# Reordering the second step of an attention batch and giving expert weights a second raw buffer

## The edit

In the step d = 1 of a batch TensorE turns the normalised rows of batch b - 2 (`turn(pay[u], x2_ps)`) after the values product instead of before it, and turns the attention output (`turn_o(0, ...)`) after the turned maxima instead of before them. ScalarE does the exponentials and the rounding of queries and keys ahead of the second normalisation, and copies the attention output ahead of the turned rows. At the end of step d = 0 VectorE splits the compressed rows (`split_c`) ahead of the statistics of the second normalisation. The raw weights get a second buffer, which is a view of the weights' own last block, so the last batch has only one. Two parts are now rounded in step d = 0, one in d = 1, none in d = 2 and one in d = 3. The split of the second of the two parts stands in d = 1 after the first maxima.

```diff
-        wraw = sb("wraw", [128, 2, D], F32)
+        last_part = ws[:, E - 1, DC - 1, :, :, :, :].rearrange("p w d s n -> p (w d s n)")
+        wraw = [sb("wraw", [128, 2, D], F32)[:, :, :],
+                last_part[:, 0:4 * D].bitcast(F32).rearrange("p (w d) -> p w d", w=2)]
+        PARTS = ((0, 1), (2,), (), (3,))
...
# SyncE
-                    if not (isinstance(b, int) and b == 0 and d == 0):
-                        sp.wait_ge(w_low, NG * b + d)
+                    own_buffer = isinstance(b, int) and b == LAST
+                    u = 0 if own_buffer else d % 2
+                    if not (isinstance(b, int) and b == 0 and d < 2):
+                        sp.wait_ge(w_low, NG * b + d - (not own_buffer))
...
                     load_part(b, 1)
+                    load_part(b, 2)
                     residual(b - 1)
-                    load_part(b, 2)
                     load_part(b, 3)
...
# ScalarE
-                        if d == 1 and back2:
-                            ln2(b - 2, u, before < 4)
...
                             round_qk(n + 3, (d + 3) % NG)
+                        if d == 1 and back2:
+                            ln2(b - 2, u, before < 4)
...
+                        if back1 or d > 0:
+                            copy_o(n - 1, (d - 1) % NG, u)
                         if d == 1 and back2:
                             copy_turned(x2_ps, b - 2, x2t, x2_turned)
-                        if back1 or d > 0:
-                            copy_o(n - 1, (d - 1) % NG, u)
...
-                        if not (last and d == 3):
-                            round_w(b, d)
+                        for part in PARTS[d]:
+                            round_w(b, part)
...
# VectorE
                             maxima(n + 2, 0)
+                        if d == 1:
+                            split_w(b, 1)
...
+                        if d == 0 and not last:
+                            split_c(b + 1)
                         if d == 0 and back2:
                             ln2_stats()
-                        if d == 0 and not last:
-                            split_c(b + 1)
...
-                        if not (last and d == 3):
-                            split_w(b, d)
+                        for part in PARTS[d]:
+                            if part != 1:
+                                split_w(b, part)
...
# TensorE
-                        if d == 1 and back2:
-
-                            if last:
-                                pe.wait_ge(v_ready, B)
-                            pe.wait_ge(x2_ready, b - 1)
-                            turn(pay[u], x2_ps)
...
                             values(n - 1, (d - 1) % NG)
+                        if d == 1 and back2:
+
+                            if last:
+                                pe.wait_ge(v_ready, B)
+                            pe.wait_ge(x2_ready, b - 1)
+                            turn(pay[u], x2_ps)
...
-                        if d == 1 and back1:
-                            pe.wait_ge(o_read, NG * b)
-                            if back2:
-                                pe.wait_ge(x2_turned, b - 1)
-                            else:
-                                pe.wait_ge(c_split, b + 2)
-                            turn_o(0, 1 - u)
...
                             turn_max(n + 1, (d + 1) % NG)
+                        if d == 1 and back1:
+                            pe.wait_ge(o_read, NG * b)
+                            if back2:
+                                pe.wait_ge(x2_turned, b - 1)
+                            else:
+                                pe.wait_ge(c_split, b + 2)
+                            turn_o(0, 1 - u)
                         pe.wait_ge(exp_done, 2 * n + 1)
                         scores_t(n, d, 1)
```

More of the change, by code:

```diff
@@ L436, in attention @@
         ln_loaded, res_loaded, scattered = sem("ln_loaded"), sem("res_loaded"), sem("scattered")
-        wraw = sb("wraw", [128, 2, D], F32)
-        w_loaded, w_high, w_low = sem("w_loaded"), sem("w_high"), sem("w_low")
+        last_part = ws[:, E - 1, DC - 1, :, :, :, :].rearrange("p w d s n -> p (w d s n)")
+        wraw = [sb("wraw", [128, 2, D], F32)[:, :, :],
+                last_part[:, 0:4 * D].bitcast(F32).rearrange("p (w d) -> p w d", w=2)]
+        w_loaded = [sem(f"w_loaded{u}") for u in range(2)]
+        w_high, w_low = sem("w_high"), sem("w_low")
         w1_rows = w1.rearrange("e (c p) f -> (e c) p f", p=128)
@@ L609, in load_part @@
                 def load_part(b, d):
-                    if not (isinstance(b, int) and b == 0 and d == 0):
-                        sp.wait_ge(w_low, NG * b + d)
[L613 to L616, removed]
+                    own_buffer = isinstance(b, int) and b == LAST
+                    u = 0 if own_buffer else d % 2
+                    if not (isinstance(b, int) and b == 0 and d < 2):
+                        sp.wait_ge(w_low, NG * b + d - (not own_buffer))
+                    sp.dma_start(wraw[u][:, 0, :], w1_rows[bass.ds(b, 1), :, d * D:(d + 1) * D]
+                                 .rearrange("o p f -> (o p) f")).then_inc(w_loaded[u], 16)
+                    sp.dma_start(wraw[u][:, 1, :], w2_rows[bass.ds(NG * b + d, 1), :, :]
+                                 .rearrange("o p f -> (o p) f")).then_inc(w_loaded[u], 16)
                 def batch(b):
@@ L664, in round_w @@
                 def round_w(b, d):
-                    n = NG * b + d
-                    act.wait_ge(w_loaded, 32 * n + 32)
-                    act.copy(w_part(b, d, 0), wraw[:, :, :]).then_inc(w_high, 1)
+                    own_buffer = isinstance(b, int) and b == LAST
+                    u = 0 if own_buffer else d % 2
+                    act.wait_ge(w_loaded[u], 64 * b + 32 * (d if own_buffer else d // 2) + 32)
+                    act.copy(w_part(b, d, 0), wraw[u]).then_inc(w_high, 1)
                 def exps(n, g, q):
@@ L804, in _ @@
                 copy_o(NG * B - 1, NG - 1, LAST % 2)
-                round_w(LAST, NG - 1)
                 ln2(LAST - 1, (LAST - 1) % 2)
@@ L869, in split_w @@
                     dve.wait_ge(w_high, NG * b + d + 1)
-                    dve.tensor_tensor(w_part(b, d, 1), wraw[:, :, :], w_part(b, d, 0),
+                    u = 0 if isinstance(b, int) and b == LAST else d % 2
+                    dve.tensor_tensor(w_part(b, d, 1), wraw[u], w_part(b, d, 0),
                                       ALU.subtract).then_inc(w_low, 1)
@@ L1096, in _ @@
                 norm_o(LAST, 1, BQ)
-                split_w(LAST, NG - 1)
                 logits(LAST - 1)
```

## What the kernel has to compute

```
h = tok(x)                                   # 16 x 250 x 256
c_q, c_kv = ln(h) @ W_dq, ln(h) @ W_dkv      # compressed rows, width 64
Q, K, V = c_q @ W_uq, c_kv @ W_uk, c_kv @ W_uv
attn = softmax(causal(Q K^T / 4)); h = h + (attn V) @ W_o
logits = ln(h) @ router_w + router_b         # top 2 of 8, gates
h = h + sum over e of gate_e * (gelu(ln(h) @ w1[e] + b1[e]) @ w2[e] + b2[e])
```

## Where the time went without the edit

| | |
|---|---|
| median of three runs | 1015.02 us |
| profiled execution, and its span | 1016.59 us, 1014.7 us |
| TensorE busy (matmul) | 929.0 us, 92% |
| VectorE busy | 653.0 us, 64% |
| ScalarE busy | 530.0 us, 52% |
| GpSimd busy | 242.9 us, 24% |

### Its profile

How to read it: one execution, slowest core, us unless ns; L and a number is a source line. 1 busy time by engine, 2 the same in 40 slices (tenths; PEclk the granted TensorE clock), 3 DMA queues, 4 the chain that set the end, 5 groups by cost and what they waited for, 6 DMA issues and landing times. The chain is left out here.

```text
span 1014.7 us, 28191 instructions
## 1 busy us (share of the span) xinstructions
PE 929.0 (92%) x9079; PEld 776.3 (77%) x9080; DVE 653.0 (64%) x1810; ACT 530.0 (52%) x1058; POOL 242.9 (24%) x291
## 2 busy tenths in 40 slices
PE   2999799999998999999998779999999999999996
PEld 2787567777776777777776678889899899889875
DVE  4222677888888888888886545555555555555543
ACT  1232578888787878788876404233233333323331
POOL 4000000022222211122222331233223223224322
PEclk9899799999999999999997879999999999999999
DMA  4122111232223222322232242223223323322310
GB/s 89 54 66 74 32 53 52 74 86 79 90 85 94 82 75 70 92 81 79 82 90 75 73 130 74 48 39 58 47 43 59 48 43 58 49 43 46 45 28 2
DMA packets 70189, 65.56 MB, mean 65 GB/s; under 512 B 19772, under 2 KB 63734, under 8 KB 70006
## 3 DMA queue, kind: packets, MB, share of 16 engines
q1 hardware_dynamic: 51286, 47.30, 17.0%
q0 software_dynamic: 18272, 16.98, 9.7%
q10 hardware_dynamic: 576, 0.56, 0.2%
HBM read 37.87 MB, written 27.73 MB: 65 GB/s over the span
## 5 line engine op out<-in xcount | busy, mean ns | idle before, releaser
L1575 ACT ACTIVATE hg<-ps,b1s 128x256 f32<-128x256 f32 (+1 forms) x312 | 115.5, 452 | 261.6 <-PE ps L1734 261.6
L1734 PE MATMUL ps<-xs,ws 128*128 128x256 bf16 (+1 forms) x1872 | 199.4, 263 | 2.6 <-issue 1.9
L1734 PEld LDWEIGHTS ps<-xs,ws 128*128 x1872 | 171.5, 98 | 26.4 <-issue 4.7
L1749 PE MATMUL ps<-ws,hs 128*128 x1680 | 189.7, 273 | 0.0
L1749 PEld LDWEIGHTS ps<-ws,hs 128*128 128x128 bf16 x1680 | 163.8, 98 | 19.3 <-issue 0.3
L821 POOL TENSOR_TENSOR rstd<-var_e,minus_half 125x2 f32<-125x2 f32 x33 | 25.6, 776 | 439.9 <-DVE var_e L931 439.8
L1691 POOL DMA_INDIRECT out<-yt,target x70 | 113.9, 1628 | 48.1 <-issue 48.1
L671 ACT ACTIVATE p<-ps 125x752 f32<-125x752 f32 x128 | 102.1, 797 | 19.3 <-PE ps L1220 17.8
L1625 DVE CAST hs<-hg 128x1024 bf16<-128x1024 f32 (+1 forms) x78 | 49.9, 640 | 83.4 <-ACT hg L1575 83.1
L687 ACT ACTIVATE qs<-ps 2x500 fp32r<-2x500 f32 x128 | 74.0, 578 | 31.9 <-PE ps L1252 30.1
L1627 DVE TENSOR_TENSOR hs<-hg,hs 128x1024 bf16<-128x1024 f32 (+1 forms) x78 | 87.1, 1116 | 2.7
(11 more groups left out here) (220 smaller groups left out, 1582.7 us busy)
## 6 DMA issues: line engine op xcount, KB each, us to landing
wraw<-in_L_ffn_w SPq DMA_DIRECT2D x128, 128.0 KB
tile_in<-rows SPq DMA_DIRECT2D x31, 272.0 KB, 3.1
h_ln<-acc SPq DMA_DIRECT2D x17, 250.0 KB
acc<-ws SPq DMA_DIRECT2D x16, 250.0 KB
h_new<-acc SPq DMA_DIRECT2D x16, 250.0 KB
out<-h_new SPq DMA_DIRECT2D x16, 250.0 KB
out<-yt,target POOLq DMA_INDIRECT x70, 4.1
tile_in<-rows SPq DMA_DIRECT2D x8, 136.0 KB, 2.1
```

The costliest lines, as they stand in the source:

```text
L1575: ins = act.activation(hg[u][:, j, 0:n * 128], hidden(j)[:, 0:n * 128], ACT.Gelu, bias=b1s[:, bass.ds(e, 1), j])
L1734: mm = pe.matmul(hidden(j)[:, 0:m * 128], w, xs[u][:, c, xp, 0:m * 128], start=n == 0, stop=n == 3 * DC - 1)
L1749: mm = pe.matmul(ps[:, BY + u, t * D:(t + 1) * D], hs[u][:, j, hp, t * 128:(t + 1) * 128], w, start=j == 0 and hp == 0 and wp == 0, stop=j ...
```

## On the chip

New time over old: 1.0428, so slower.

The changed kernel took 1060.18 us (median of four runs, 1057.8 to 1060.81) against 1016.13 us of the kernel before in the same session: a ratio of 1.0428, 95% interval 1.0405 to 1.0451. It is 44 us slower. The profiled execution took 1059.94 us, with a span of 1058.1 us against 1014.7.

What follows compares the result with a forecast made beforehand. In attention TensorE and VectorE wait on each other in turn, the second step being longest. A net loss of 0.4 us on each of 14 batches (6 us) plus 3 us in the last gave 1024 us, between 1004 and 1036.

Steps and rivals of the forecast that it cites:

- the split starts no earlier, and the statistics later: VectorE, second step: split put first still waits for ScalarE's rounding; statistics start about 317.53 instead of 315.25, 2.28 us later.
- TensorE then waits about 2.0 us ahead of the turn of the normalised rows: Second step: the turn begins at about 321.75 instead of 319.47; the values product moved ahead fills some 0.9 us.
- this loses 1.1 us a batch: Second step: TensorE idle about 2.0 us in place of 0.67 and a later 0.3, about 1.1 us lost a batch.
- 0.67 us for the wait of the kernel before at the same place: TensorE's idle time ahead of the turn at 319.47 before the change, counted against the new 2.0 us.
- the weight part taken out of the third step of a batch: Third step loses a weight part that took VectorE 0.69 us; most of that was to come back.
- The 0.84 us by which VectorE was said to hold TensorE up at a batch's start: At the next batch's start VectorE holds up TensorE by 0.84 us, so most of the 0.69 us comes back.
- 0.4 us for each batch, 6 us in all: Net loss in attention after the weight part's gain: 0.4 us on each of 14 batches, 6 us.
- the last batch's single buffer costs 3 us: Last batch, first step: two weight parts with one raw buffer make ScalarE wait for split and load, 3 us once.
- ScalarE's earlier exponentials release nothing that ends last: Attention's second step: moving ScalarE's exponentials earlier was expected to bring no gain; no size given.
- The way to 1001 us, with all gaps closed: Opposite case: second-step gaps close, third step's 0.69 us returns; 1.2 us in 14 batches less 3; faster by over 0.5%: 0.26.

## Review

### Why the prediction was wrong

The prediction had the direction (slower, at a chance of 0.54) and the delay that causes it, but not what the delay costs: it gave 1024 us (1004 to 1036) where 1060.18 was measured. The main cause of the 44 us is the split of the compressed rows put ahead of the statistics on VectorE: TensorE's wait that follows lengthens each batch, and it costs about half of the 44 us through TensorE's clock. With these two alone put back in the old order the changed kernel took 1024.21 us, ratio 1.0059, and a batch at full clock 28.81 us in place of 30.14 (28.55 before the change); with the split alone moved in the kernel before it took 1087.9 us.

- That the split starts no earlier, and the statistics later: right. VectorE's wait for ScalarE's rounding went from 3.0 to 19.3 us in eleven batches.
- That TensorE then waits about 2.0 us ahead of the turn of the normalised rows: right, it is 2.27 us.
- That this loses 1.1 us a batch: too small. The prediction took off 0.67 us for the wait of the kernel before at the same place. That number came from an untypical batch: among eleven batches TensorE's products had waited there once, 0.7 us in all. That batch took 29.09 us, the nine others measured 28.2 to 28.6. From scores to scores the second step grew from 7.59 to 9.37 us, so by 1.78.
- That the weight part taken out of the third step of a batch (four steps) gives most of 0.69 us back: wrong. With the weights as before the change and all else changed, a batch at full clock takes 30.17 us against 30.14. The 0.84 us by which VectorE was said to hold TensorE up at a batch's start was the idle time of a weight load; the products waited 0.61 us. With the new weights the fourth step is shorter by 0.52 us, and 0.36 us of that is lost again in the next batch's first step, part of it where ScalarE's exponentials now end the wait, and 0.12 in the third.
- So 0.4 us for each batch, 6 us in all, was the term that failed: at full clock it is 1.6 us, some 19 us in twelve batches.
- The step left out altogether is what a longer wait does to TensorE's clock. The prediction counted the idle time and let the work after it run at the speed of before. In the changed kernel TensorE's clock fell to 1.2 GHz right behind this wait in eight of twelve batches, such a batch took 31.0 to 33.9 us, and TensorE's busy time rose by 21 us. With 24 products put into the wait the clock stayed at 1.00 in all eight batches measured, the turn came no earlier, and the kernel took 1039.95 us, ratio 1.0213 against 1.0428: 22 us.
- That the last batch's single buffer costs 3 us: right, though the estimate named no row that it came from. ScalarE waits 3.63 us for the load, and TensorE 5.09 us ahead of that batch's turn; with the weights as before and all else changed TensorE waits 1.95 us there, so 3.1 less.
- That ScalarE's earlier exponentials release nothing that ends last: no run moved them alone. Together with the other moved orders they take some 37 us back from what the split alone costs (a ratio of 1.0324 against 1.0688, both with the weights as before). But by the trace they have a price. With the statistics back in front of the split ScalarE normalises 1.8 us after GpSimd's result is there, because it is still at the work now put ahead, and TensorE still waits about 1 us.
- The way to 1001 us, with all gaps closed, was added up from 0.67, 0.3 and 0.69 us a batch. These make 1.66 and not the 1.2 that stands there. No run was faster than the kernel before.

In the profiles, twelve batches account for 35.7 of the 43.4 us by which the span grew, 19 of them as wait at full clock and 16 through the clock, and the stretch from the last batch's second step to the last normalisation for another 2.9. The remaining 5 us, most of them ahead of the twelve batches (178.50 against 174.93 us at their start), were not traced to a single cause.

### What to carry to other kernels

Before an instruction is moved to the front of an engine's fixed order, look at what it waits for: if its input ends last anyway, whatever it passes is delayed by the whole wait and nothing is gained. Read a wait from its total and count, not from one batch. And when a change makes TensorE idle for longer at a place that comes again in each batch, price the products behind the gap at both clock levels, or put filling work into the gap.

### What the runs showed of the hardware

Behind a gap of about 2.3 us in otherwise dense work TensorE's granted clock fell from 2.4 to 1.2 GHz in eight of twelve batches, and not in the other four: gaps of 2.27 us had both outcomes in one execution, with means over a whole batch of 0.85 to 1.00. With the split alone moved in the kernel before, and gaps of about 3.0 us (20.9 us in seven), every batch between 213 and 449 us was below full clock. With 1.51 us of small products in the gap of the changed kernel and 0.83 us left idle, none of the eight batches between 207 and 448 us was. Nor did the clock fall between 200 and 500 us with the statistics put back, where gaps of about 1 us are left.
